# Output projection of ten tiles during the last head pair, and a rearranged first stage

### Which function is being tuned?

```
x   = X                                   # 4 x 4096 x 1024, f32
P   = layernorm(x) @ W_in + b_in          # 16 heads, each Q,K,V,G of 64
W   = (1e-4 + cdist(Q, K)) ** -2          # per head, 4096 x 4096
W   = W / (1e-4 + sum(W, -1))
H   = G * (W @ V)
x   = x + H @ W_out + b_out
out = x + layernorm(x) @ sign(W_ffn).T
```

### What was edited?

The changes of the last stage: in the last pair's blocks 14 to 53, TensorE computes seven of the eight pairs' part of the output projection for the first ten tiles (20 halves), in place of the zero products, and VectorE adds each half to x. In the last stage those ten tiles then take one pair's matmuls only. x and b_out are loaded earlier, into tiles of other buffers, and the signs of W_ffn are taken in two blocks after the last scores, in place in its own tile.

The changes of the first stage: x has eight buffers in place of four; the ones are written by GpSimd instead of VectorE; bias and esum have a semaphore of their own; and each 512 columns of K and Q of the first pair go to Kh and Qh as soon as they are evacuated, by GpSimd's queue.

```
+XR = 8
+NEARLY = 10
+    EARLY0 = 14
...
-    xst = [at(f"xst{i}", [128, D], F32, o_yr + 4096 * i) for i in range(4)]
+    xst = [at(f"xst{i}", [128, D], F32, o_yr + 4096 * i) for i in range(XR)]
...
@@ sync_prog @@
-            if t >= 4:
-                sync.wait_ge(s_xn, t - 3)
+            if t >= XR:
+                sync.wait_ge(s_xn, t - XR + 1)
...
+                    sync.dma_start(out=Kh[hp][0:64, :], in_=st[a0:a0 + 64, 0:SLEN]).then_inc(s_kq[hp], 16)
+                    sync.dma_start(out=Qh[hp][0:64, :],
+                                   in_=st[a0:a0 + 64, SLEN:SLEN + TOWN]).then_inc(s_kq[hp], 16)
                 else:
-                    sync.wait_ge(s_e0, GPP)
                     sync.wait_ge(s_ms, 6)
-                sync.dma_start(out=Kh[hp][0:64, :], in_=st[a0:a0 + 64, 0:SLEN]).then_inc(s_kq[hp], 16)
-                sync.dma_start(out=Qh[hp][0:64, :], in_=st[a0:a0 + 64, SLEN:SLEN + TOWN]).then_inc(s_kq[hp], 16)
                 sync.wait_ge(s_hl, 2 * q + 2)
...
+        for t in range(NEARLY):
+            if t == 7:
                 sync.wait_ge(s_av, UPP * (NPAIR - 1))
             sync.dma_start(out=xt[t][:], in_=x_h[t * 128:(t + 1) * 128, :]).then_inc(s_xt[t], 16)
+        sync.dma_start(out=boutb[:], in_=bout_h).then_inc(s_bo, 16)
+        sync.dma_start(out=wffn[:], in_=wffn_h).then_inc(s_wf, 16)
         sync.wait_ge(s_S, NU)
         sync.wait_ge(s_av, NU)
-        sync.dma_start(out=boutb[:], in_=bout_h).then_inc(s_bo, 16)
...
@@ tensor_prog @@
+        def early_outproj(j, part):
+            g = (j - EARLY0) // 2
+            step = 2 * ((j - EARLY0) % 2) + part
+            if step == 0:
+                tensor.wait_ge(s_wo, 16)
+                tensor.wait_ge(s_h, NACC - 8)
+                tensor.wait_ge(s_v, 8 * (NPAIR - 1))
+                if g >= 2:
+                    tensor.wait_ge(s_pe, g - 1)
+            t, half = g // 2, g % 2
+            for p in range(2 * step, min(2 * step + 2, NPAIR - 1)):
+                i = tensor.matmul(ppb[g % 2], Hp[p][:, t * 128:(t + 1) * 128],
+                                  woutb[:, p * D + half * 512:p * D + (half + 1) * 512],
+                                  start=(p == 0), stop=(p == NPAIR - 2))
+            if step == 3:
+                i.then_inc(s_pm, 1)
...
+            early = NB - BPP <= b < NB and 0 <= j - EARLY0 < 4 * NEARLY
+            if early:
+                early_outproj(j, 0)
...
+            if early:
+                early_outproj(j, 1)
             if late >= 0:
-                weighted_v(late + 1, (0, 1), 0 if extra and j in BUSY else 4)
+                weighted_v(late + 1, (0, 1), 0 if early or extra and j in BUSY else 4)
...
+            first = NPAIR - 1 if t < NEARLY else 0
             for half in range(2):
-                for p in range(NPAIR):
+                for p in range(first, NPAIR):
...
@@ vector_prog @@
-        for i in range(2):
-            vector.memset(Vs[i][:].rearrange("p (t c) -> p t c", c=192)[:, :, 64:128], 1.0).then_inc(s_ms, 1)
-            vector.memset(Kh[i][64:68, :], 1.0).then_inc(s_ms, 1)
-            vector.memset(Qh[i][64:68, :], 1.0).then_inc(s_ms, 1)
...
+        def add_early(g):
+            t, c0 = g // 2, 512 * (g % 2)
+            vector.wait_ge(s_pm, g + 1)
+            vector.wait_ge(s_xt[t], 16)
+            vector.tensor_tensor(out=xt[t][:, c0:c0 + 512], in0=ppb[g % 2], in1=xt[t][:, c0:c0 + 512],
+                                 op=ALU.add).then_inc(s_pe, 1)
...
@@ scalar_prog @@
+        def signs(c0):
+            scalar.wait_ge(s_wf, 16)
+            for c in range(c0, c0 + 4):
+                scalar.activation(out=sgn[c][:], in_=wffn[:, c * D:(c + 1) * D], func=AF.Sign).then_inc(s_sg, 1)
...
+            if b in (NB + 1, NB + 2):
+                signs(4 * (b - NB - 1))
...
@@ gpsimd_prog @@
+        for i in range(2):
+            if i == 1:
+                gpsimd.wait_ge(s_ms, 3)
+            gpsimd.memset(Vs[i][:].rearrange("p (t c) -> p t c", c=192)[:, :, 64:128], 1.0).then_inc(s_ms, 1)
+            gpsimd.wait_ge(s_ms, 3 * i + 1)
+            gpsimd.memset(Kh[i][64:68, :], 1.0).then_inc(s_ms, 1)
+            gpsimd.wait_ge(s_ms, 3 * i + 2)
+            gpsimd.memset(Qh[i][64:68, :], 1.0).then_inc(s_ms, 1)
...
             gpsimd.tensor_tensor(out=sq[:, (m % 2) * 512:(m % 2) * 512 + 512], in0=st[:, c0:c0 + 512],
                                  in1=st[:, c0:c0 + 512], op=ALU.mult).then_inc(s_ksq, 1)
+            for hp in range(2):
+                dst = Kh[hp] if g[0] == "K" else Qh[hp]
+                gpsimd.dma_start(out=dst[0:64, g[1] * 512:(g[1] + 1) * 512],
+                                 in_=st[64 * hp:64 * hp + 64, c0:c0 + 512]).then_inc(s_kq0, 16)
...
         for t in range(NTO):
             gpsimd.wait_ge(s_xt[t], 16)
+            if t < NEARLY:
+                gpsimd.wait_ge(s_pe, 2 * t + 2)
             gpsimd.tensor_tensor(out=xt[t][:], in0=xt[t][:], in1=boutb[:], op=ALU.add).then_inc(s_xb, 1)
```

More of the change, by code:

```diff
@@ L29 @@
 YB = 5
+XR = 8
+KQ0 = 64
 LAGB = 4
@@ L110, in build_nc @@
     nc.const_aps.register(F32, EPS * EPS, cst[:, 2:3])
-    xst = [at(f"xst{i}", [128, D], F32, o_yr + 4096 * i) for i in range(4)]
-    xn = [at(f"xn{i}", [128, D], BF16, o_yr + 16384 + 2048 * i) for i in range(2)]
-    bns = [at(f"bns{i}", [128, 12], F32, o_yr + 20480 + 64 * i) for i in range(2)]
+    xst = [at(f"xst{i}", [128, D], F32, o_yr + 4096 * i) for i in range(XR)]
+    xn = [at(f"xn{i}", [128, D], BF16, o_yr + 32768 + 2048 * i) for i in range(2)]
+    bns = [at(f"bns{i}", [128, 12], F32, o_yr + 36864 + 64 * i) for i in range(2)]
     mv = [at(f"mv{i}", [128, 2], F32, o_lns + 32 * i) for i in range(2)]
@@ L119, in build_nc @@
     wffn = at("wffn", [128, NCH * D], F32, o_xnt + 16384)
-    sgn = at("sgn", [128, NCH * D], BF16, o_yr + 16384)
-    xt = [at(f"xt{i}", [128, D], F32, o_st + 4096 * i if i != 3 else o_xnt + 61440) for i in range(NTO)]
-    boutb = at("boutb", [128, D], F32, o_yr + 12288)
+    sgn = [at(f"sgn{i}", [128, D], BF16, o_xnt + 16384 + 4096 * i) for i in range(NCH)]
+    boutb = at("boutb", [128, D], F32, o_xnt + 49152)
+    xt_home = ([o_st + 4096 * i for i in range(3)] + [o_xnt + 53248 + 4096 * i for i in range(3)] + [o_w + 4096]
+               + [o_v[0] + 4096 * i for i in range(3)] + [o_v[1] + 4096 * i for i in range(3)]
+               + [o_k[0], o_k[0] + 4096, o_k[1]])
+    xt = [at(f"xt{i}", [128, D], F32, xt_home[i]) for i in range(NTO)]
     xn2 = [at(f"xn2{i}", [128, D], BF16, o_yr + 2048 * i) for i in range(2)]
@@ L138, in build_nc @@
     s_cst = sem("cst_loaded")
-    s_xld = [sem(f"x_loaded{i}") for i in range(4)]
+    s_par = sem("bias_esum_loaded")
+    s_xld = [sem(f"x_loaded{i}") for i in range(XR)]
     s_ms = sem("ones_set")
@@ L158, in build_nc @@
     s_hl = sem("hl")
+    s_kq0 = sem("first_kq")
     s_kq = [sem("kq0"), sem("kq1")]
@@ L175, in build_nc @@
     s_o = sem("outproj")
+    s_pm = sem("early_outproj")
+    s_pe = sem("early_added")
     s_x1 = sem("x1")
@@ L234, in sync_prog @@
         for t in range(NT):
-            if t >= 4:
-                sync.wait_ge(s_xn, t - 3)
[L237 to L240, removed]
+            if t >= XR:
+                sync.wait_ge(s_xn, t - XR + 1)
+            sync.dma_start(out=xst[t % XR][:], in_=x_h[t * 128:(t + 1) * 128, :]).then_inc(s_xld[t % XR], 16)
+            if t == 1:
+                sync.dma_start(out=bias[:], in_=bias_h).then_inc(s_par, 16)
+                sync.dma_start(out=esum[:], in_=esum_h).then_inc(s_par, 16)
         for q in range(NPAIR):
@@ L261, in sync_prog @@
         sync.wait_ge(s_ppf, GPP * (NPAIR - 1))
[L262 to L266, removed]
+        sync.wait_ge(s_kq[0], KQ0 + 96 * (NPAIR - 1))
+        sync.wait_ge(s_kq[1], KQ0 + 96 * (NPAIR - 1))
+        for t in range(NEARLY):
+            if t == 7:
                 sync.wait_ge(s_av, UPP * (NPAIR - 1))
             sync.dma_start(out=xt[t][:], in_=x_h[t * 128:(t + 1) * 128, :]).then_inc(s_xt[t], 16)
+        sync.dma_start(out=boutb[:], in_=bout_h).then_inc(s_bo, 16)
+        sync.dma_start(out=wffn[:], in_=wffn_h).then_inc(s_wf, 16)
         sync.wait_ge(s_S, NU)
         sync.wait_ge(s_av, NU)
-        sync.dma_start(out=boutb[:], in_=bout_h).then_inc(s_bo, 16)
-        for t in range(7, NTO):
+        for t in range(NEARLY, NTO):
             sync.dma_start(out=xt[t][:], in_=x_h[t * 128:(t + 1) * 128, :]).then_inc(s_xt[t], 16)
@@ L294, in rowsum @@
                           start=(m == 0), stop=(m == 11)).then_inc(s_ksum, 1)
-        tensor.wait_ge(s_cst, 64)
+        tensor.wait_ge(s_cst, 32)
         tensor.wait_ge(s_zero, 1)
@@ L326, in tensor_prog @@
                 tensor.wait_ge(s_ksq, m + 1)
+                tensor.wait_ge(s_par, 32)
                 rowsum(pA[0], m, row_of(*PRO[t - 4]))
@@ L334, in scores @@
             if u % 64 == 0:
-                tensor.wait_ge(s_kq[hp], 96 * (h // 2 + 1))
+                tensor.wait_ge(s_kq0, 384)
```

(40 more changed lines are left out.)

### What does the profiler show before the change?

One profiled execution on the slowest core, in us unless ns is written; L12 is line 12 of the kernel. 1 busy time (PEld: TensorE's weight loads), 2 busy tenths in 40 slices (PEclk: granted clock), 3 DMA queues, 4 the chain that ended last, 5 costly groups with the idle time before them and its releaser, 6 DMA issues.

```text
span 2231.1 us, 27584 instructions; the slowest of 8 cores (2205.4 to 2231.1 us)
## 1 busy us (share of the span) xinstructions
PE 1783.4 (80%) x7496; PEld 632.6 (28%) x7496; DVE 1639.9 (74%) x1704; ACT 2008.7 (90%) x1758; POOL 1938.0 (87%) x582
## 2 busy tenths in 40 slices
PE   4957878778777877787877887787778888888898
PEld 2412222222222222222222222222222222222343
DVE  8747777877777787777777777778777776676554
ACT  3669999999999999999999999999999999999311
POOL 1159999999999999999999999999999999999800
PEclk9979999999999999999999999999999999999888
DMA  6520101010010101010101001010100024000311
GB/s 174 149 49 1 24 1 25 1 24 1 1 25 1 24 1 25 1 24 1 25 0 24 1 1 25 1 24 1 25 1 15 1 67 128 1 1 0 123 57 66
DMA packets 16001, 63.57 MB, mean 28 GB/s; under 512 B 2800, under 2 KB 3184, under 8 KB 14576
## 3 DMA queue, kind: packets, MB, share of 16 engines
q1 hardware_dynamic: 13408, 51.33, 8.0%
q0 software_dynamic: 2448, 10.49, 2.9%
HBM read 50.93 MB, written 8.39 MB: 27 GB/s over the span
## 4 chain that ended last, share of the span: by engine, by line
ACT 40%; PE 28%; DVE 15%; issue 14%; DMA 1%; POOL 1%; ACTq 1%; DVEq 0%; SPq 0%; POOLq 0%
ACT yr L691 23%; ACT yr L702 14%; DVE yr L558 13%; PE pS L342 9%; PE pp L283 5%; PE pA L418 4%; PE pp L479 3%; PE pS L456 3%; PE pp L293 2%; ACT sE L712 1%; POOL wr L773 1%; ACT sq L697 0%; PE pA L293 0%; PE pS L304 0%; DVE bns L542 0%
## 5 line engine op out<-in xcount | busy, mean ns | idle before, releaser
L773 POOL TENSOR_TENSOR wr<-yr 128x2048 bf16<-128x2048 f32 x512 | 1838.4, 3599 | 76.7 <-ACT yr L702 67.4
L558 DVE SCALAR_TENSOR_TENSOR yr<-yr,pS 128x1024 f32<-128x1024 f32 x1024 | 1205.2, 1217 | 481.7 <-ACT yr L691 480.4
L691 ACT ACTIVATE yr<-pS 128x1024 f32<-128x1024 f32 x1024 | 1014.6, 1065 | 29.0 <-PE pS L342 26.3
L702 ACT ACTIVATE yr<-yr 128x2048 f32<-128x2048 f32 x512 | 1003.9, 1961 | 0.0
L342 PE MATMUL pS<-Qh,Kh 68*128 68x512 bf16 x2048 | 615.9, 382 | 396.7 <-DVE yr L558 382.1
L418 PE MATMUL pA<-wr,Vs 128*128 128x512 bf16 x2048 | 700.6, 383 | 2.8 <-POOL wr L773 2.8
L342 PEld LDWEIGHTS pS<-Qh,Kh 68*128 68x128 bf16 x2048 | 138.6, 96 | 801.5 <-issue 793.7
L418 PEld LDWEIGHTS pA<-wr,Vs 128*128 128x128 bf16 x2048 | 189.2, 97 | 328.0 <-issue 132.9
L283 PE MATMUL pp<-XnT,Wkq 128*128 128x512 bf16 x768 | 230.8, 390 | 3.0 <-ACT XnT L675 3.0
L283 PE MATMUL pp<-XnT,Wvg 128*128 128x512 bf16 x768 | 223.5, 380 | 0.8 <-ACT Vs L660 0.8
L422 PE MATMUL pA<-wr,zero 128*64 128x512 bf16 x520 | 137.4, 387 | 0.0
(11 more groups left out here) (58 smaller groups left out, 764.9 us busy)
## 6 DMA issues: line engine op xcount, KB each, us to landing
xst<-x SPq DMA_DIRECT2D x32, 512.0 KB, 4.6
Kh<-st SPq DMA_DIRECT2D x16, 512.0 KB
xt<-x SPq DMA_DIRECT2D x16, 512.0 KB, 12.7
y<-xt SPq DMA_DIRECT2D x16, 512.0 KB, 2.6
Wkq<-w_kq POOLq DMA_DIRECT2D x8, 512.0 KB, 5.2
Wvg<-w_vg POOLq DMA_DIRECT2D x8, 512.0 KB, 5.2
Qh<-st SPq DMA_DIRECT2D x16, 256.0 KB
wffn<-w_ffn SPq DMA_DIRECT2D x1, 4096.0 KB, 21.6
```

The lines of the kernel that those rows point to most:

```text
L558: vector.scalar_tensor_tensor(out=yr[:, o:o + 1024], in0=yr[:, o:o + 1024], scalar=0.5 / EPS, in1=pS[u % 2][:], op0=ALU.add, op1=ALU.mult) ...
L691: scalar.activation(out=yr[:, o:o + 1024], in_=pS[u % 2][:], func=AF.Abs_reciprocal_sqrt).then_inc(s_p1, 1)
L702: scalar.activation(out=yr[:, o:o + 2048], in_=yr[:, o:o + 2048], func=AF.Abs_reciprocal_sqrt, bias=EPS * EPS, scale=2.0 * EPS).then_inc(s ...
L773: gpsimd.tensor_tensor(out=wr[b % YB][:], in0=yr[:, o:o + 2048], in1=yr[:, o:o + 2048], op=ALU.mult).then_inc(s_sq, 1)
```

### How long did it take before?

| what | value |
| --- | --- |
| median of three runs | 2219.21 us |
| profiled execution, its time and span | 2232.72 us, 2231.1 us (slowest core) |
| busy share PE, DVE, ACT, POOL | 80%, 74%, 90%, 87% |
| x (32 loads), first statistics to last normalised tile | 18.73 to 101.3 us |
| first scores | 127.73 us |
| last square ends | 2074.0 us |
| PE busy, 2140 to 2160 us | 20.00 of 20.00 us, granted clock 0.81 |
| DVE busy, 2140 to 2160 us | 10.33 of 20.00 us |
| ACT, POOL and DVE busy, 1950 to 2000 us | 49.90, 48.15 and 33.96 of 50.00 us |
| load of w_out, issued and time to landing | 1834.8 us, 24.4 us |

### What was predicted before the run?

The prediction took TensorE to bound the last stage, ScalarE the last pair and loads the changed first stage's start: 2219 - 27 + 1 - 13.5 = 2180 us, between 2168 and 2194.

### Faster or slower?

The edit saved 1.2% of the run time.

The changed kernel takes 2198.43 us (median of four runs, 2197.81 to 2198.70). The ratio to before is 0.9876, with a 95% interval of 0.9829 to 0.9923: faster, by less than forecast (2180 us, 2168 to 2194). They are 2217.9 us before (12 of 16 runs beside the experiments) and 2198.4 us after: 19.5 us less, a ratio of 0.9912. (The ratio of 0.9876 takes in two of the first four runs before, of 2238.76 and 2239.13 us.)

A forecast was written before the change was run, and what follows sets the result against it.

The forecast's parts named there:

- the largest term: Last stage: eight short tiles in the loop save 2.7 us each, 22 us.
- The start, 2219 us: Whole kernel before the change: the time of 2219 us from which the predicted gains were subtracted.
- A short tile takes about 6.2 us, bound by VectorE and by ScalarE's copy: Last stage: a tile losing 14 of 16 out_proj matmuls takes about 6.2 us instead of 8.92.
- 5 us ahead of the first FFN product: Last stage, before the loop: b_out present and fewer first out_proj matmuls save about 5 us.
- the term of 27 us: Whole last stage: short tiles in the loop and the earlier start before it together save 27 us.
- First stage, 8 us at its start: First stage: VectorE no longer starts after the ones; loads become the limit, so 8 us of the possible 12.
- First stage, 5.5 us by moving K and Q early: End of first stage: first scores no longer wait behind large moves of K and Q, saving 5.5 us.
- The last pair, a loss of 1 us: Last pair: 140 matmuls replace 160 zero products, VectorE gains 20 additions; ScalarE is the limit, so 1 us charged.
- The fear that the two engines would lose 2 us at each of the 20 halves: Last pair: TensorE and VectorE wait for each other, losing 40 us, leaving about 2219 us; within 1%: 0.04.

### Why was the prediction wrong on the size and right on the direction?

The forecast was 2180 us, a gain of 39 us: 27 in the last stage, 13.5 in the first, less 1 in the last head pair. Measured were 2198 us, a gain of 19.5. **The step that failed is the largest term, 22 us from eight short tiles that save 2.7 us each. The main cause is that it was priced from tiles of a core whose TensorE ran at a granted clock of 0.81: 8.92 us each. At full clock (1.00, 2.4 GHz) the same tile takes 7.35 us, and a short one, without most of its output projection, 6.19 us in the mean, so a tile saves 1.2 us, not 2.7; and seven short tiles lie in the loop, not eight. That makes 8.1 us in place of 22.** With the early projection alone taken out again the kernel took 2208.4 us against 2198.4 with it: it is worth 10.0 us in all. The second miss is the first stage, 8 us in place of 13.5.

- *The start, 2219 us.* It fitted executions with both dies near full clock (2217.9 us), but the profiled execution was another one (2232.72 us, cores 4 to 7 at 0.84 in the last stage, cores 0 to 3 at 0.96 to 1.00). The forecast took its start from the one and the price of a tile from the other. The profile named the discrepancy: 2232.72 us beside a median of 2219.21, and a clock row of 8 at its end. The last stage was 156.9 us on the die at the lower clock and 135.9 on the other, and is 120.7 after: 36 us less on the one, 15 on the other.
- *A short tile takes about 6.2 us, bound by VectorE and by ScalarE's copy.* Right on the time, 6.19 us in the mean of seven, but partly by luck. The terms named, VectorE's 5.0 us and two additions of 0.69 us, make 6.4 and not 6.2, and the 5.0 us were read while GpSimd was adding b_out. The mean is made of two kinds of tile. The later ones take 5.49 us: TensorE (4.1 us) and the copy that nothing hides (1.0 us) stand in their chain, and VectorE does not. The first ones take up to 7.5 us, because GpSimd adds b_out for 38.75 us and VectorE's normalisation then takes up to 2.83 us instead of 0.81. With that addition left out all short tiles but the first take 5.5 us, and the kernel took 2191.5 us. The page "SBUF — State Buffer" of the Trainium skill (section "Who interferes with whom") says that GpSimd and VectorE share a pair of ports, and that a tensor_scalar in a mode that uses both of VectorE's ports is blocked while a GpSimd instruction holds the pair. The trace agrees in so far as this instruction took 0.81 us alone and up to 2.83 beside additions of 2.4 us each (38.75 us for 16); which mode it ran in is not shown.
- *5 us ahead of the first FFN product.* About right, and rather low. The last stage of cores 0 to 3 is 15.2 us shorter, and the tiles of the loop account for 8.1 of them, which leaves 7 us. From the end of the last square to that product it was 24.0 us on core 0 before and is 14.7 us on core 5 after; three short output projections run there, not two. So it is the tiles' overestimate, 22 us against 8.1, that made the term of 27 us too large.
- *First stage, 8 us at its start.* The direction was right, and so was the reason, that the loads would then be the limit; the size was half. VectorE's first statistics started at 10.9 instead of 18.7 us, but those of the second tile only at 16.0 instead of 20.2, and from there the pace was the old one. 4.2 us remained, in the mean of the cores, where the first of the small DMA moves that end the stage is issued (from hl, the last rows of the score operands; 114.9 to 110.7 us). With the first two weight loads issued 7.5 us later, the second tile starts at 10.4 us, the first move from hl is issued at 106.9 us and the kernel took 2193.2 us: the weights on GpSimd's queue had held x back. The page "DMA: Bandwidth & Descriptors" of the Trainium skill (section "SWDGE vs HWDGE vs iDMA") says that each DMA engine takes turns between the queues that serve DMAs issued from GpSimd and those that serve DMAs issued from SyncE. The traces agree in so far as x, on SyncE's queue, came earlier as soon as the weights on GpSimd's queue stood back.
- *First stage, 5.5 us by moving K and Q early.* About half: from the first move of hl to the first scores it was 10.1 us in the mean of the cores before (11.8 on the core that the forecast read), and 7.4 after; core 1, the slowest core of the profile after, shows 6.2. With the first stage alone changed the kernel took 2210.0 us, so that stage is worth 8 us in all, not 13.5.
- *The last pair, a loss of 1 us.* Right within what the runs can tell. The loop, from the first square to the last, takes 1938.1 us with the early projection and 1937.9 us without, in the mean of the cores. In the 160 us from 1900 to 2060 us ScalarE, the limit there, was busy 157.3 us with it and 159.3 us without, so some 2 us were lost in the pair. One thing was overlooked: with the zero products gone, TensorE's granted clock fell to 0.95 to 0.97 in that stretch. With two zero products put back into each block of the early projection it was 1.00 on all cores, and the kernel took 2200.1 us, no less. The fear that the two engines would lose 2 us at each of the 20 halves did not come true.

Step by step, the time went from 2217.9 us before to 2210.0 with the first stage changed, to 2208.4 with the earlier loads and signs (1.6 us, not clear of the spread of the runs) and to 2198.4 with the early projection. Two things stay open. What lowers the clock of a die in some executions wasn't tried: before, cores 0 to 3 ran the same last stage at 0.96 to 1.00 beside cores 4 to 7 at 0.84. And the early projection shortens the last stage by 14 us in the mean of the cores (134.8 to 120.7 us) while the time, which is that of the slowest core, falls by 10 and the mean span of the cores by 12. Loops differ between cores (1934 to 1949 us after), mostly ahead of the last pair: on core 1, with the longest, ScalarE stood idle for 19.0 us from 300 to 1900 us, on the others for 8.4 to 12.5; why is not known.

### What carries over to other kernels?

Before a price is read from a stage, compare its granted clock and the span on all cores, and take the rows from an execution that fits the time to be forecast: a tile that shrinks is worth what it costs at that clock, up to the next limit. Count which tiles still lie in the loop: where a product runs two tiles ahead, three of them are done before the loop's first full turn. An engine that is started earlier gains only as much as its second input comes earlier; look at what else is on the DMA engines in these microseconds. A long row of additions on GpSimd is not free for VectorE, even where hardly anything waits for them.

### What did the runs show of the hardware?

- One die ran the same 16 products in 4.20 us, at a granted clock of 0.81, while the other die of the same execution took 3.45 us at 1.00 (2.4 GHz); cores 5 and 0 were both busy for 20.00 of 20.00 us in 2140 to 2160 us. The 0.81 is neither of the two levels, 1.2 and 2.4 GHz, and it is even: it stands in every stretch of core 5 from 2100 to 2231 us, and the weight loads between these products start every 0.26 us.
- VectorE's tensor_scalar (128x1024, f32 to bf16) took 0.81 us alone and up to 2.83 us beside GpSimd's tensor_tensor. VectorE's sum of the same size with one operand in PSUM kept its 1.21 to 1.22 us beside it.
- With 13.5 in place of 11.5 products per block (4 scores, 4 with V, 3.5 of the output projection, and 2 that add zero), the granted clock of the last pair rose from 0.95 to 0.97 up to 1.00, and ScalarE's busy share with it (157.3 to 159.7 of 160 us), but the kernel's time did not change by anything that the runs can tell.
